# Half-step tables per pair, separate layer-norm and gate buffers, and routing in four pieces in a vision block on eight cores

### Which function is being tuned?

```python
def reference(x, tok_W, tok_b, qkv_w, proj_w, proj_b, rpe_w, fc_sh, proj_sh, w1, w2, router_w, bias):
    h = einsum("npd,hd->nph", patchify(x), tok_W) + tok_b     # 64 images, 196 tokens, 768 -> 192
    h = h + attention(layernorm(h))                           # 12 heads of 16, relative position bias from q
    h = h + ffn(layernorm(h))
def attention(x):
    q, k, v = qkv(x)                                          # q scaled by 16 ** -0.5
    s = softmax(q @ k.T + take_along_axis(q @ rpe_w, bucket))
    return (s @ v) @ proj_w.T + proj_b
def ffn(x):                                                   # shared expert and 2 of 8, squared relu
    p = sigmoid(x @ router_w.T); idx = top_k(p + bias, 2)
    g = one_hot(idx) * p[idx] / (p[idx].sum() + 1e-20)
    return square(relu(x @ fc_sh)) @ proj_sh + sum_e g_e * (square(relu(x @ w1_e)) @ w2_e)
```

### Which lines change?

All engines' work is placed by tables: for each kind of work one row for each pair, one entry for each piece, in half steps (24 to a pair). `due` gives the pieces of a half step; kinds of the finishing pair count from the end of its attention, kinds of the coming pair from the start of the attention before it. In step units of before, layer norm 1 of pairs 2 and 3 stands at half steps 1 to 5 and xt at 7 to 9 (before 11 to 16); that of pair 1 at 9 to 14. Routing, one piece at half step 14 before, is at 14, 15, 16 and 17 for pairs 0 to 2, and the gates' transpose at 18 (before 15). `xn` and `high` exist twice, `comb` has its own buffer, and the waits between the two layer norms are gone. Where the tables hold the other kinds (tok, qk, v, y, inv, proj, x2t, shared, logits) the half steps are those of before or one off.

```diff
-INV_AT, INV_LAST_AT, PROJ_AT, X2T_AT, HIDDEN_AT, LOGITS_AT, COMB_AT = 0, 2, 3, 4, 5, 6, 7
-TILES_AT = {(6, 0): (0,), (6, 1): (1,), (7, 0): (2, 3), (7, 1): (4,), (8, 0): (5,), (9, 0): (6, 7), (10, 0): (8,), (11, 0): (9,),
-            (12, 0): (10,), (12, 1): (11,)}
-SQUARED_AT = {7: (0, 1), 8: (2, 3, 4), 9: (5,), 10: (6, 7), 11: (8,), 12: (9,), 13: (10, 11)}
-GATED_AT = {9: (0, 1), 10: (2, 3), 11: (4, 5), 12: (6, 7), 13: (8,), 14: (9, 10), 15: (11,)}
...
+NEVER = -1000
+FINISHING = ("inv", "o", "proj", "h2", "norm2", "x2t", "shared", "logits", "route", "combt", "fc", "squares", "y", "last")
+TENSOR = {
+    "inv": ((1, 1, 4), (1, 1, 4), (1, 1, 4), (1, 1, 4)),
+    "proj": ((6, 7), (6, 7), (6, 7), (6, 7)),
+    "x2t": ((9, 9), (9, 9), (9, 9), (9, 9)),
+    "shared": ((11, 11), (11, 11), (11, 11), (11, 11)),
+    "logits": ((12,), (12,), (12,), (12,)),
+    "combt": ((18,), (18,), (18,), (15,)),
+    "v": ((NEVER, 28), (18, 28), (18, 28), (18, 28)),
+    "xt": ((NEVER, NEVER), (12, 12), (7, 7), (7, 7)),
+    "qk": ((NEVER, NEVER, 25), (19, 20, 22), (20, 21, 23), (19, 21, 23)),
...
+SCALAR = {
+    "x2t": ((9, 9), (9, 9), (9, 9), (9, 9)),
+    "combt": ((18,), (18,), (18,), (15,)),
+    "norm1": ((NEVER,), (10,), (5,), (4,)),
+    "xt": ((NEVER, NEVER), (12, 12), (7, 7), (7, 7)),
...
+VECTOR = {
+    "o": ((2, 2, 5), (2, 2, 5), (2, 2, 5), (2, 2, 5)),
+    "h2": ((7, 8), (7, 8), (7, 8), (7, 8)),
+    "norm2": ((8,), (8,), (8,), (8,)),
+    "x2t": ((10, 10), (10, 10), (10, 10), (11, 11)),
+    "route": ((14, 15, 16, 17), (14, 15, 16, 17), (14, 15, 16, 17), (14, 14, 14, 14)),
+    "norm1": ((NEVER, NEVER, NEVER), (9, 9, 10), (1, 4, 4), (1, 3, 4)),
+    "xt": ((NEVER, NEVER), (13, 14), (8, 9), (8, 9)),
+    "qk": ((NEVER, 24, 26), (21, 22, 24), (21, 22, 24), (20, 22, 24)),
...
+POOL = {
+    "norm2": ((8,), (8,), (8,), (8,)),
+    "shared": ((11, 11), (11, 15), (8, 8), (8, 8)),
+    "norm1": ((NEVER,), (10,), (4,), (4,)),
...
-LN1_AT, XN_AT, XT_AT = 5, 6, 6
-QK_AT, V_AT = (9, 10, 11), (8, 2)
...
+def due(plan, kind, H):
+
+    ahead = 1 if kind in FINISHING else -1
+    return [(p, n) for p, row in enumerate(plan[kind]) for n, at in enumerate(row) if at + 2 * UNITS * (p + ahead) == H]
...
-        xn = sb("xn", [HALF, TILES, CD])
+        xn = [sb(f"xn_{which}", [HALF, TILES, CD]) for which in range(2)]
...
+        comb = sb("comb", [HALF, TILES, COPIES, EXPERTS])
...
-        high = sb("high", [128, PT], f32r)
+        high = [sb(f"high_{which}", [128, PT], f32r) for which in range(2)]
...
-        comb = xn[:].rearrange("q t c -> q (t c)")[:, 0:TILES * 128].rearrange("q (t a e) -> q t a e", t=TILES, e=EXPERTS)
...
-                if which:
-                    act.wait_ge(xt_ready, 2 * min(n + 2, PAIRS))
-                    if n:
-                        act.wait_ge(combt_ready, n)
-                elif n:
-                    act.wait_ge(xt_ready, 2 * n)
-                    if n > 1:
-                        act.wait_ge(x2t_ready, 2 * (n - 1))
+                if n:
+                    act.wait_ge(x2t_ready if which else xt_ready, 2 * n)
                 for t in range(TILES):
-                    last = nc.scalar.activation(xn[:, t, 0:C], src[:, t, :], ACT.Identity, bias=neg_mean[:, which, t:t + 1],
+                    last = nc.scalar.activation(xn[which][:, t, 0:C], src[:, t, :], ACT.Identity, bias=neg_mean[:, which, t:t + 1],
...
-            def xt_out(q):
-
-                if q > 1:
-                    act.wait_ge(x2t_in, 2 * (q - 1))
-                for c in range(2):
-                    act.wait_ge(xt_ready, 2 * q + c + 1)
-                    nc.scalar.copy(xt[:, 0, :] if c == 0 else high[:], at("xt", q, c)[:, 0:PT]).then_inc(xt_high_in, 1)
-
-            def x2t_out(f):
-
-                act.wait_ge(xt_in, 2 * min(f + 2, PAIRS))
-                for c in range(2):
-                    act.wait_ge(x2t_ready, 2 * f + c + 1)
-                    nc.scalar.copy(x2t[:, 0, :] if c == 0 else high[:], at("x2t", f, c)[:, 0:PT]).then_inc(x2t_high_in, 1)
+                nc.scalar.copy(xn[which][:, :, C:CD], xn[which][:, :, CLO:C]).then_inc(xn_ready[which], 1)
+
+            def xt_out(q, c):
+
+                act.wait_ge(xt_ready, 2 * q + c + 1)
+                if q:
+                    act.wait_ge(xt_in, 2 * q)
+                nc.scalar.copy(xt[:, 0, :] if c == 0 else high[0][:], at("xt", q, c)[:, 0:PT]).then_inc(xt_high_in, 1)
+
+            def x2t_out(f, c):
+
+                act.wait_ge(x2t_ready, 2 * f + c + 1)
+                if f:
+                    act.wait_ge(x2t_in, 2 * f)
+                nc.scalar.copy(x2t[:, 0, :] if c == 0 else high[1][:], at("x2t", f, c)[:, 0:PT]).then_inc(x2t_high_in, 1)
...
-                dve.wait_ge(xt_ready, 2 * min(f + 3, PAIRS))
...
+                if part == 0:
+                    dve.wait_ge(exp_ready, f + 1)
+                    then(nc.vector.tensor_scalar(sig[:, 1], sig[:, 0], 1.0, None, ALU.add))
+                    then(nc.vector.reciprocal(sig[:, 2], sig[:, 1]))
+                    then(nc.vector.tensor_tensor(picked[:], sig[:, 2], b_rt[:], ALU.add), ahead_of_max=True)
+                if part == 1:
+                    for t in range(TILES):
+                        last = nc.vector.max(top[:, t, :], picked[:, t, :])
+                    then(last, ahead_of_max=True)
+                    for t in range(TILES):
+                        last = nc.vector.max_index(top_at[:, t, :], top[:, t, :], picked[:, t, :])
+                    then(last)
+                    then(nc.vector.tensor_copy(top_no[:], top_at[:]))
+                if part == 2:
+                    for best in range(2):
+                        last = nc.vector.tensor_tensor(hot[:, best], expert_no[:],
+                                                       top_no[:, :, best:best + 1].to_broadcast([HALF, TILES, EXPERTS]),
+                                                       ALU.is_equal)
+                    then(last)
+                    then(nc.vector.tensor_tensor(kept[:, 0], hot[:, 0], hot[:, 1], ALU.add))
+                    then(nc.vector.tensor_tensor(kept[:, 1], kept[:, 0], sig[:, 2], ALU.mult))
+                if part == 3:
+                    then(nc.vector.tensor_reduce(weight_sum[:, 0], kept[:, 1], AX.X, ALU.add))
+                    then(nc.vector.tensor_scalar(weight_sum[:, 1], weight_sum[:, 0], 1e-20, None, ALU.add))
+                    nc.vector.reciprocal(weight_sum[:, 2], weight_sum[:, 1]).then_inc(comb_ready, 1)
+
+                    dve.wait_ge(comb_ready, 2 * f + 1)
+                    if f:
+                        dve.wait_ge(combt_ready, f)
+                    nc.vector.tensor_tensor(comb[:], kept[:, 1].unsqueeze(2).to_broadcast([HALF, TILES, COPIES, EXPERTS]),
+                                            weight_sum[:, 2].unsqueeze(2).unsqueeze(3).to_broadcast([HALF, TILES, COPIES, EXPERTS]),
+                                            ALU.mult).then_inc(comb_ready, 1)
...
-                if chain and s == INV_AT + 1:
-                    o_norm(f, 0)
-                    o_norm(f, 1)
-                if chain and s == PROJ_AT + 1:
-                    h2_from(f, 1)
+                    bias(S, part)
+                    row_max(S, part)
+                for f, n in due(VECTOR, "inv", H):
+                    inverse(f)
+                for q, g in due(VECTOR, "qk", H):
+                    qk_low(q, g)
+                for f, g in due(VECTOR, "o", H):
+                    o_norm(f, g)
+                for f, b in due(VECTOR, "h2", H):
+                    h2_from(f, b)
+                for f, n in due(VECTOR, "norm2", H):
                     moments_of(1, f)
-                if chain and s == X2T_AT + 1:
-                    x2t_stacks(f)
-                if q < PAIRS and s == XT_AT + 2:
-                    xt_stacks(q)
-                if chain and s == LOGITS_AT + 1:
-                    route(f)
-                if added_due(ADDED_FIRST_AT, S):
-                    pass_added(*added_due(ADDED_FIRST_AT, S))
-
-                if S < ALL_UNITS:
-                    bias(S, 1)
-                    row_max(S, 1)
-                if chain and s == INV_LAST_AT:
-                    o_norm(f, 2)
-                if q < PAIRS and s == LN1_AT:
-
-                    dve.wait_ge(h_ready, 2 * q)
-                    statistics(0, h[:, q], 0)
-                    statistics(0, h[:, q], 1)
-                    moments_of(0, q)
-                if chain and s == PROJ_AT:
-                    h2_from(f, 0)
-                if added_due(ADDED_AT, S):
-                    pass_added(*added_due(ADDED_AT, S))
-                for tile in all_tiles_due(S):
-                    if by_vector(*tile):
-                        gated_square(*tile)
+                for f, c in due(VECTOR, "x2t", H):
+                    x2t_stacks(f, c)
+                for q, n in due(VECTOR, "norm1", H):
+                    if n < 2:
```

(196 more changed lines are left out.)

182 lines of the change are left out of this document (37 added, 145 removed), and 24 rows, old and new, of tables (POOL, SCALAR, TENSOR, VECTOR).

### What does the profiler show before the change?

How to read it: one execution, slowest core, us unless ns; L and a number is a source line. 1 busy time by engine, 2 the same in 40 slices (tenths; PEclk the granted TensorE clock), 3 DMA queues, 4 the chain that set the end, 5 groups by cost and what they waited for, 6 DMA issues and landing times.

```text
span 399.5 us, 7621 instructions; the slowest of 8 cores (391.9 to 399.5 us)
## 1 busy us (share of the span) xinstructions
PE 345.4 (86%) x2558; PEld 300.4 (75%) x2558; DVE 289.5 (72%) x978; ACT 210.1 (53%) x688; POOL 111.6 (28%) x138
## 2 busy tenths in 40 slices
PE   7688997888895769999987699999897889977896
PEld 5677885766684658888886588889886779977796
DVE  0458999869998995798889957998899942425331
ACT  1043787667756738865467377755665581043100
POOL 1110232211102314923013039240123574105510
PEclk9959899689998859999999589999999599989999
DMA  7991122100000005500000048000000830001921
GB/s 203 275 339 63 46 77 60 33 2 1 2 2 0 2 2 110 134 2 2 1 2 1 2 87 187 0 2 2 1 2 2 197 76 1 2 1 23 198 53 32
DMA packets 13608, 22.20 MB, mean 56 GB/s; under 512 B 2362, under 2 KB 10556, under 8 KB 13312
## 3 DMA queue, kind: packets, MB, share of 16 engines
q1 hardware_dynamic: 13568, 21.70, 21.2%
HBM read 10.86 MB, written 1.20 MB: 30 GB/s over the span
## 4 chain that ended last, share of the span: by engine, by line
PE 45%; DVE 37%; ACT 8%; issue 4%; DMA 2%; SPq 1%; POOL 1%; DVEq 0%; ACTq 0%; POOLq 0%
DVE bank L904 17%; PE bank L1126 12%; PE bank L1288 10%; DVE neg_max L914 6%; PE bank L1191 4%; PE bank L1135 4%; PE bank L1304 4%; PE bank L1230 3%; PE bank L1179 3%; PE bank L1207 2%; ACT probs L689 2%; ACT xn L638 2%; DVE stats L839 2%; DVE k L884 2%; DMA x<-in_x 1%
## 5 line engine op out<-in xcount | busy, mean ns | idle before, releaser
L904 DVE SCALAR_TENSOR_TENSOR bank<-masks,diff,bank 98x140 f32<-98x140 uint8 (+2 forms) x576 | 150.6, 337 | 11.8 <-PE bank L1179 11.8
L689 ACT ACTIVATE probs<-bank,neg_max 98x196 f32<-98x196 f32 x192 | 80.4, 429 | 47.9 <-DVE neg_max L914 47.8
L1126 PE MATMUL bank<-x2t,w_fc 128*128 128x392 f32 x280 | 68.5, 391 | 8.2 <-DVE xt L855 6.4
L1126 PEld LDWEIGHTS bank<-x2t,w_fc 128*128 128x128 f32 x280 | 55.4, 215 | 10.5 <-DVE xt L855 7.0
L1191 PE MATMUL bank<-ident,probs 98*98 98x98 f32 x384 | 54.6, 268 | 9.0 <-ACT probs_t L707 9.0
L1288 PE MATMUL bank<-w_out,hid 128*98 128x192 f32 x336 | 60.9, 332 | 0.5 <-DVE o L923 0.5
L914 DVE TENSOR_REDUCE neg_max<-bank 98x2 f32<-98x392 f32 x96 | 54.4, 566 | 3.3
L1288 PEld LDWEIGHTS bank<-w_out,hid 128*98 128x98 f32 x336 | 54.5, 168 | 2.2 <-issue 0.9
L707 ACT COPY probs_t<-bank 98x392 f32<-98x392 f32 x96 | 47.3, 492 | 13.4 <-PE bank L1191 13.2
L576 POOL TENSOR_TENSOR hid<-hid 128x392 f32<-128x392 f32 x42 | 35.3, 843 | 67.0 <-ACT hid L736 66.9
L1191 PEld LDWEIGHTS bank<-ident,probs 98*98 98x98 f32 x384 | 39.0, 136 | 18.8 <-ACT probs_t L707 9.6
(11 more groups left out here) (100 smaller groups left out, 383.2 us busy)
## 6 DMA issues: line engine op xcount, KB each, us to landing
late_gates<-comb_t SPq DMA_DIRECT2D x28, 196.0 KB, 3.4
x<-in_x SPq DMA_DIRECT2D x16, 294.0 KB, 4.0
late_gates<-comb_t SPq DMA_DIRECT2D x24, 98.0 KB, 3.2
hid<-in_w_fc SPq DMA_DIRECT2D x1, 1792.0 KB, 11.1
w_out<-in_w_out SPq DMA_DIRECT2D x1, 1344.0 KB
out<-x SPq DMA_DIRECT2D x8, 147.0 KB
w_tok<-comb_t SPq DMA_DIRECT2D x4, 196.0 KB, 2.8
w_tok<-comb_t SPq DMA_DIRECT2D x8, 98.0 KB, 2.6
```

The costliest lines, as they stand in the source:

```text
L689: last = nc.scalar.activation(probs[:, U % PROB_BUFS, e, half, :], scores[0:HALF, half * TOKENS:(half + 1) * TOKENS], ACT.Exp, bias=neg_ma ...
L904: nc.vector.scalar_tensor_tensor(out=sc, in0=masks[:, half, m, lo:hi], scalar=diff[:, 2 * img + half, of:of + 1], in1=sc, op0=ALU.mult, op ...
L1126: last = nc.tensor.matmul(out_ap, left[0:rows], right[0:rows], start=i == 0, stop=i == len(terms) - 1)
```

### What were the times without the change?

| | |
|---|---|
| median of 3 runs | 404.44 us (400.76 to 405.0) |
| the profiled execution, time and span | 401.24 us, 399.5 us on the slowest core |
| cores | 391.9 to 399.5 us, granted clock 0.910 to 0.931 |
| busy: PE, PE weight load, DVE, ACT, POOL | 345.4, 300.4, 289.5, 210.1, 111.6 us |
| chain that ended last | PE 45%, DVE 37%, ACT 8%, issue 4%, DMA 2% |

### What was expected?

TensorE was taken to bound the kernel away from the turn of a pair, VectorE at it. Waits and half clock at two turns summed to 17 us, of which 12 were kept: 392 us, range 382 to 405.

### Faster or slower?

Change in run time: -4.6%.

The changed kernel takes 384.25 us (median; 383.37 to 384.88), the kernel before 402.67 us beside it: a ratio of 0.954, 95% interval 0.947 to 0.961, so 18.4 us faster. The profiled execution took 383.97 us, with a span of 382.2 us on the slowest core.

A forecast was written before the change was run, and what follows sets the result against it.

The forecast's parts named there:

- TensorE bounds the kernel outside the turn, VectorE in it: Whole kernel: TensorE busy 19.7 of 20 us away from the turn, VectorE 18.9 of 20 us at the turn.
- The two waits for the coming pair go: Second turn: TensorE's waits for normalised rows and for VectorE's part of xt should both vanish, 5.6 us.
- I keep two thirds: First two turns: of 17 us counted, part returns because VectorE has no less to do; 12 us kept.
- the part said to come back as waits for maxima: TensorE: part of the removed waits returns as waits for maxima, so two thirds of 17 us are kept.
- Routing cut into pieces: VectorE at the turn: routing in four pieces with bias and maxima between them; no separate size given.
- The drain is nearly unchanged: End of the kernel: the drain was forecast to stay nearly unchanged.
- The half clock at 6 us, some 4 of them at the second turn: TensorE behind the waits: half-clock work gives back about 4 us at the second turn, 2 us at the first.
- The way to the other side: Early pieces crowd full TensorE, gates and hid come late, clock drops elsewhere: 409 us; slower by over 1%: 0.13.
- gates come late: Gates come three half steps later, falling on GpSimd, idle 72% of the span; in the slower case, ScalarE and GpSimd run into them.

### Why was the prediction right, and which of its terms was the wrong size?

The prediction was 392 us (382 to 405) and faster; measured were 384.25 us against 402.67, a gain of 18.4 us where 10.7 us from this median (12 us from the median of before that it started from) was forecast.

**The main cause, as measured.** At the turn of a pair (steps 6 to 11, where the pair before is routed and the next one prepared) TensorE and VectorE waited for one another because of the order of VectorE's list, and two parts of the change end that. VectorE's work in the second turn is nearly the same (31.8 us busy of 40.1 before, 31.1 of 32.6 in the changed kernel, core 0); its idle time fell from 8.3 to 1.5 us, and TensorE's waits of 2.44 and 3.13 us there went. With layer norm 1 and xt (the transposed rows behind it) of the coming pair put back late the kernel took 395.8 us, 11.6 us more; with routing put back into one piece 392.5 us, 8.2 us more. With both put back it took 400.8 and 398.0 us in the two executions that can be compared, not shown to be faster than before. In the first two turns the two parts add up, in the whole time not quite. The separate buffers and the small moves of the tables are what is left then; they are not shown to bring anything.

**TensorE bounds the kernel outside the turn, VectorE in it: held outside, and in the turn only for the changed kernel.** The halves between the turns stayed within 0.7 us of before, the turns shrank by 6.1, 7.5 and 1.9 us. In the kernel before, VectorE was busy 79% of the second turn and waited 4.8 us in one piece for TensorE's scores; now it is busy 95% of it. In a run of the kernel before, 11 more products in TensorE's first wait let the next wait grow from 3.13 to 5.69 us and moved nothing forward up to it. (That kernel took 404.6 us against 402.2, but 15 further products stood where TensorE had work, and most of the loss is theirs.) The Trainium skill, in "Perfetto Trace Analysis", section "Optimization Strategy", says that where the most contended engine changes over time, interleaving the regimes may help. The trace agrees: with xt of the coming pair moved into the stretch before the turn and routing cut up, VectorE went from 79% to 95% busy.

**The two waits for the coming pair go: held, but one of them was not read to the end.** It was named the wait for the VectorE part of xt, and it is one, but what waited were expert products, for the PSUM banks in which the transposed rows lay. In the kernel before, moving only that VectorE part ahead of routing gave 396.9 us, 4.6 us less, with no work taken out of the turn. So part of what the early xt brings is order alone. Load is small: the early xt takes 1.2 us out of VectorE's list of the second turn. The same section of the Trainium skill says that a gap repeated on the engine that should be full can mean too little SBUF or PSUM for the next tile; the repeated 3.27 and 3.13 us were such a gap.

**"I keep two thirds" of 17 us: the term of the wrong size.** The prediction counted 17 us of waits and half clock at the first two turns and let a third come back. These turns gave 13.6 us (6.1 and 7.5), four fifths of what was counted. Its reason, that VectorE has no less to do, was right (31.8 and 31.1 us); the part said to come back as waits for maxima did so only in short pieces, of 1.34 us at most at the second turn.

**Routing cut into pieces: named, but with no price of its own.** It was worth 8.2 us in the time, and 1.9, 3.0 and 2.3 us at the three turns. With it whole, VectorE gave no maximum for 6.8 us and TensorE waited 4.04 us in one piece (second turn, core 0). The third turn, which has no coming pair, was left out of the sum, and it gave 1.9 us by the cut alone: with only layer norm 1 and xt late it stayed at 27.2 us, with routing whole it was 29.8.

**"The drain is nearly unchanged": missed, by 2.9 us** (75.6 to 72.7). It was as short or shorter with both main parts put back (70.6 us), so it comes from neither. Nor need it come from the tables: one core of the kernel before, core 5, had a drain of 72.7 us and a third turn of 28.5, with 3.4 us of low clock in that turn where six other cores had 10.2, and in the kernel before with more products in TensorE's second turn, whose later steps are unchanged, all eight cores had drains of 73.5 to 73.6 us. So the length goes in part with where the clock falls; what sets that stays open.

**The half clock at 6 us, some 4 of them at the second turn: direction right, somewhat too large.** In the kernel before, the clock fell at every core's second turn; in the changed kernel five of the eight cores keep it at 1.00 there, and TensorE's busy time fell by 8.5 us over the span of core 0. But busy time at low clock is not time of the kernel. Ahead of the second wait, low clock cost nothing: with that stretch kept at 1.00 by added products, the second wait began earlier and ended no earlier. Behind the second wait it cost about 3 us: with layer norm 1 and xt late, two cores left that wait 11.7 us into the turn, and the one at full clock ended the turn at 34.7 us, the one at half clock at 37.8 us (ten products in 2.03 and 3.24 us). At the first turn no such pair of cores was compared.

**The way to the other side did not happen.** The prediction's way to a slower kernel was that early pieces crowd the stretch where TensorE is full and that gates come late. The gates do come late for GpSimd, whose waits for their transfers grew from 14.6 to 35.8 us, but no wait of TensorE is put down to GpSimd; and the early layer norm fits into the half where VectorE had room (17.8 of 20 us now, 17.0 before).

### What carries over to other kernels?

Where one engine fills and another waits in one stretch of a periodic schedule, look at the order of the full engine's list before its load: put what frees a shared PSUM bank ahead of the long block behind it, and cut the long block so that the other engine's feed runs between. Compare the full engine's busy time in the stretch with the length of the stretch: here 8.3 us of 40.1 were idle, and 6.8 of them went. Ask of each wait what resource ended it, a bank or the data. Filling a wait with work to keep the clock up brought nothing here where the next wait ended by another engine's list. And take the sum over all repeats of the stretch, with those that have only one of the two parts.

### What did the hardware show beyond that?

Cores that run the same program differ in where their clock falls. At the second turn of the changed kernel core 0 kept 1.00, core 5 fell to 0.50 although its longest wait in the 11 us ahead of it was 0.61 us, a wait that core 0 has too:

```profile
210.00:215.00 5.00, 4.22 (x40) 3.33 (x37) 4.82 (x19) 4.41 (x18) 0.72 (x1) 1.00 0.00 0
215.00:220.00 5.00, 4.80 (x47) 3.78 (x44) 4.82 (x27) 2.36 (x10) 2.48 (x3) 1.00 0.02 5
```

```profile
210.00:215.00 5.00, 5.00 (x29) 3.75 (x29) 4.82 (x27) 2.38 (x8) 0.84 (x1) 0.50 0.02 5
215.00:220.00 5.00, 5.00 (x23) 4.38 (x23) 4.76 (x19) 2.29 (x7) 2.03 (x3) 0.50 0.00 0
```

Core 0 is the first pair of lines, core 5 the second (core 5 runs some 5 us ahead). With the low clock, of the two levels the 1.2 GHz one, core 5 has TensorE busy without a gap and takes 35.0 us for the turn against 32.6. There the 13.7 us of low clock cost 2.4 us. In the kernel before, where waits filled that stretch, core 6 had the least low clock of all cores in its second turn (10.2 us, the others 13.7) and took 40.3 us there, against a median of 40.1.
